# Zero products on TensorE from the start, and four input groups turned a step later on VectorE

**Profiler page.** The page is one execution under the profiler, slowest core; times in us unless marked ns, Lnnn a source line. Parts: engine busy times, 40 slices in busy tenths (PEclk is TensorE's granted clock), DMA queues, the critical chain, the costliest instruction groups (busy, mean ns, idle before and its releaser), DMA issues.

```text
span 231.9 us, 6120 instructions
## 1 busy us (share of the span) xinstructions
PE 209.9 (90%) x1811; PEld 204.4 (88%) x1811; DVE 174.0 (75%) x800; ACT 110.5 (48%) x401; POOL 99.7 (43%) x124
## 2 busy tenths in 40 slices
PE   1989999999999999996997999999999999989820
PEld 1879999999999999984996999999999999989710
DVE  0476798989898988788846687777777777625995
ACT  2334564646465656456136555555555555532100
POOL 6000015444545454557600366666666666650000
PEclk9999999999999999999799999999999999999995
DMA  4499794010111111111313343333333321108845
GB/s 125 92 221 223 219 320 123 28 47 23 39 36 38 36 41 35 38 47 48 104 52 79 91 109 101 84 103 85 99 92 87 88 61 48 38 3 277 277 105 123
DMA packets 37216, 22.52 MB, mean 97 GB/s; under 512 B 16485, under 2 KB 35567, under 8 KB 37184
## 3 DMA queue, kind: packets, MB, share of 16 engines
q1 hardware_dynamic: 31712, 14.82, 24.7%
q0 software_dynamic: 3168, 6.13, 8.1%
q10 hardware_dynamic: 2304, 1.19, 1.9%
HBM read 13.88 MB, written 8.70 MB: 97 GB/s over the span
## 4 chain that ended last, share of the span: by engine, by line
PE 84%; DVE 9%; issue 2%; DMA 2%; ACT 1%; ACTq 1%; DVEq 0%
PE tok_ps L623 11%; PE tok_ps L486 10%; PE y_ps L623 10%; PE uT_ps L632 5%; PE n_ps L632 5%; PE y_ps L506 5%; PE V_ps L451 5%; PE V_ps L453 4%; PE V_ps L464 3%; DVE h_all L967 3%; PE V_ps L563 2%; PE xtok_ps L441 2%; PE V_ps L459 2%; PE y_ps L507 2%; PE xsT_ps L434 2%; DVE h_all L971 2%
## 5 line engine op out<-in xcount | busy, mean ns | idle before, releaser
L395 POOL DMA_INDIRECT routed<-send,slot_all x46 | 44.2, 961 | 66.5 <-ACT send L697 31.1
L400 POOL DMA_INDIRECT results<-yo,xg x53 | 52.0, 981 | 39.6 <-issue 24.0
L940 DVE COPY w_now<-w_all 128x768 f32 x53 | 39.0, 737 | 0.2 <-issue 0.2
L623 PE MATMUL tok_ps<-xgT,w_now 128*128 128x128 f32 x216 | 28.7, 276 | 0.8 <-DVE w_now L940 0.8
L651 ACT ACTIVATE XT<-V_ps 128x128 f32<-128x128 f32 x46 | 12.8, 277 | 32.3 <-PE V_ps L464 23.9
L623 PE MATMUL y_ps<-xgT,w_now 128*128 128x128 f32 x208 | 27.5, 275 | 0.0
L623 PEld LDWEIGHTS tok_ps<-xgT,w_now 128*128 128x128 f32 x216 | 26.3, 192 | 1.0 <-ACT xgT L651 1.0
L486 PE MATMUL tok_ps<-wT,xT 128*128 128x128 f32 x184 | 26.7, 289 | 0.0
L623 PEld LDWEIGHTS y_ps<-xgT,w_now 128*128 128x128 f32 x208 | 25.3, 192 | 0.0
L486 PEld LDWEIGHTS tok_ps<-wT,xT 128*128 128x128 f32 x184 | 23.3, 198 | 0.0
L862 DVE TENSOR_TENSOR hid<-act_h,tok_ps 128x256 f32<-128x256 f32 x30 | 12.6, 421 | 11.2 <-ACT act_h L731 9.8
(11 more groups left out here) (172 smaller groups left out, 512.0 us busy)
## 6 DMA issues: line engine op xcount, KB each, us to landing
xg<-routed SPq DMA_DIRECT2D x53, 66.0 KB, 1.9
xin<-in_x_dram SPq DMA_DIRECT2D x16, 128.0 KB, 3.0
w_all<-in_L_ffn_w_dram SPq DMA_DIRECT2D x2, 1024.0 KB, 8.0
xin<-results SPq DMA_DIRECT2D x5, 384.0 KB, 4.9
w_all<-in_L_ffn_w_dram SPq DMA_DIRECT2D x2, 512.0 KB, 10.4
xin<-results SPq DMA_DIRECT2D x2, 512.0 KB, 6.6
results<-yo,xg POOLq DMA_INDIRECT x53, 2.3
routed<-send,slot_all POOLq DMA_INDIRECT x46, 2.3
```

The costliest lines, as they stand in the source:

```text
L395: pool.indirect_dma_start(out=routed, out_offset=bass.IndirectOffsetOnAxis(ap=slot_all[:, k, j:j + 1], axis=0), in_=send[:, k, j, :], in_o ...
L400: pool.indirect_dma_start(out=results, out_offset=bass.IndirectOffsetOnAxis(ap=xg[:, k % XR, D:D + 1].bitcast(I32), axis=0), in_=yo[:, k % ...
L623: ins = pe.matmul(up_ps[t.index % 2][:, q * P:(q + 1) * P], w_now[:, t.index % 3, q * P:(q + 1) * P], xgT[:, t.index % 4, :], start=True, ...
L940: dve.tensor_copy(w_now[:, k % 3, :], w_all[:, bass.ds(expert(k, words), 1), :].rearrange("p a h -> p (a h)")).then_inc(S.w_placed, 1)
```

**Starting point.**

- median of 3 runs: 234.58 us (233.6 to 235.38)
- the profiled execution: its time, its span: 233.68 us, 231.9 us
- TensorE products, weight loads (busy, share of the span): 209.9 us (90%), 204.4 us (88%)
- VectorE, ScalarE, GpSimd: 174.0 us (75%), 110.5 us (48%), 99.7 us (43%)
- mean granted clock of TensorE: 0.979

**Computes.**

```python
h = _L0_tok_ref(x, tok_W, tok_b)                 # patches of 16 steps x 32 features, stride 8: (32, 92, 128)
h = h + _L0_attn_ref(_layernorm(h), init_states, A, B, C, D)
h = h + _L0_ffn_ref(_layernorm(h), gate_w, biases, w1, w3, w2, sw1, sw3, sw2)

# _L0_tok_ref
patches = x[:, idx, :].reshape(B, n_patches, PATCH_LEN * C)
return jnp.einsum('bpf,df->bpd', patches, W) + b

# _L0_attn_ref: states X_t = X_(t-1) A + u_t B for four heads of 64, by a scan over the 92 patches,
# each state scaled by its largest magnitude, times e^2
y = jnp.matmul(x, C) + jnp.matmul(u, D)

# _L0_ffn_ref
shared = jax.nn.silu(xt @ sw1) * (xt @ sw3) @ sw2
scores = xt @ gate_w.T
_, idx = jax.lax.top_k(scores + biases, K)       # K = 2 of 8
out = jnp.einsum('te,etd->td', comb, y) + shared
```

**Change tried.** VectorE first sets a tile of 128x512 bf16 to zero. TensorE multiplies it by itself nine times before the weights' transposes and once behind them, into a PSUM bank that is overwritten later. On VectorE the turn of an input group becomes a function of its own; in steps 1 to 5 it no longer closes the step before: the third tile's group is turned at the end of step 2 instead of step 1, the fourth to sixth at the end of steps 3, 4 and 5, each behind the normed rows of that step, and the seventh right after the sixth, as before at the end of step 5.

```diff
--- before.py
+++ after.py
@@ -101,6 +101,7 @@
             return ctx.enter_context(nc.semaphore(name))
 
 
+        idle_in = sb("idle_in", [P, 512], BF16)
         ident = sb("ident", [P, P])
         iota8 = sb("iota8", [P, E])
         tri = sb("tri", [P, P], BF16)
@@ -220,7 +221,7 @@
         routed = nc.dram_tensor("routed", [E * REGION + P, RW], F32, kind="Internal").ap()
         results = nc.dram_tensor("results", [2 * TOKENS, D], F32, kind="Internal").ap()
 
-        names = ("waits_passed w_loaded w_turned tok_b_loaded small_loaded late_loaded table_warm consts_made ad_zeroed ident_zeroed ident_made x0_loaded gate_loaded "
+        names = ("waits_passed idle_made w_loaded w_turned tok_b_loaded small_loaded late_loaded table_warm consts_made ad_zeroed ident_zeroed ident_made x0_loaded gate_loaded "
                  "set_done set_copied set_vec "
                  "tok_done uT_done even_done odd_done xtok_done xsT_done y_done nT_done gate_done rank_done "
                  "xT_ready uT_copied even_copied odd_copied xsT_copied nT_copied std1_ready std2_ready "
@@ -403,11 +404,19 @@
 
         @block.tensor
         def _(pe):
+            def idle_products(n):
+
+                for _ in range(n):
+                    pe.matmul(rows_bank[:, :], idle_in[:, 0:P], idle_in[:, :], start=True, stop=True)
+
+            pe.wait_ge(S.idle_made, 1)
+            idle_products(9)
             pe.wait_ge(S.ident_made, 1)
             pe.wait_ge(S.w_turned, 2)
             for q in range(2 * NH):
                 ins = pe.transpose(tok_ps[:, q * P:(q + 1) * P], w_turned[:, q * P:(q + 1) * P], ident[:])
             ins.then_inc(S.set_done, 1)
+            idle_products(1)
 
             def turn_small():
                 pe.wait_ge(S.small_loaded, 16 * 3)
@@ -751,13 +760,22 @@
 
         @block.vector
         def _(dve):
+            dve.memset(idle_in[:], 0.0).then_inc(S.idle_made, 1)
             dve.wait_ge(S.w_loaded, 16)
             for h in range(2):
                 dve.tensor_copy(w_turned[:, h * CH:(h + 1) * CH].rearrange("d (s g f) -> d s g f", s=NH, g=STEPS),
                                 w_raw[:, h * CH:(h + 1) * CH].rearrange("d (g s f) -> d s g f", s=NH, g=STEPS)).then_inc(S.w_turned, 1)
             dve.wait_ge(S.consts_made, CONSTS)
 
-            def step(rnd, s, while_counting=None):
+            def turn_x(t):
+
+                n0, n1 = (0 if t.index == 0 else 4 * t.index + 1), 4 * t.index + 5
+                group = [n1 <= end for _, end in X_GROUPS].index(True)
+                dve.wait_ge(x_loaded[group], 16 * STEPS)
+                dve.transpose(xT[:, :, n0 * B:n1 * B].rearrange("p q (n b) -> p n q b", b=B),
+                              xin[:, n0:n1, :].rearrange("p n (q f) -> p n q f", q=NH)).then_inc(S.xT_ready, 1)
+
+            def step(rnd, s, while_counting=None, turn_after=True):
 
 
                 ln1, ln2, srt, cho, mx = (tile(rnd, s, lag) for lag in (2, 6, 8, 7, 4))
@@ -837,25 +855,26 @@
                 if t := cho:
                     wait_alone(dve, S.top_ready, t.index + 1)
                     dve.max_index(top_i[:], top_b[:], biased[:]).then_inc(S.topi_ready, 1)
-                if t := tile(rnd, s, -1):
-                    n0, n1 = (0 if t.index == 0 else 4 * t.index + 1), 4 * t.index + 5
-                    group = [n1 <= end for _, end in X_GROUPS].index(True)
-                    dve.wait_ge(x_loaded[group], 16 * STEPS)
-                    dve.transpose(xT[:, :, n0 * B:n1 * B].rearrange("p q (n b) -> p n q b", b=B),
-                                  xin[:, n0:n1, :].rearrange("p n (q f) -> p n q f", q=NH)).then_inc(S.xT_ready, 1)
+                if turn_after and (t := tile(rnd, s, -1)):
+                    turn_x(t)
 
             step(0, -1)
             dve.wait_ge(S.tok_b_loaded, 16)
             step(0, 0)
-            step(0, 1)
-            step(0, 2)
+            step(0, 1, turn_after=False)
+            step(0, 2, turn_after=False)
+            turn_x(Tile(0, 2, RING))
 
             dve.wait_ge(S.x0_loaded, 16)
             for q in range(NPAIR):
                 ins = dve.tensor_copy(XT[:, RING - 1, q, P - B:P], x0[:, q:q + 1].to_broadcast([P, B]))
             ins.then_inc(S.set_vec, 1)
             dve.wait_ge(S.gate_loaded, 16 * 2)
-            unrolled_steps(step, 3, TILES + 6)
+            for s in range(3, 6):
+                step(0, s, turn_after=False)
+                turn_x(Tile(0, s, RING))
+            turn_x(Tile(0, 6, RING))
+            unrolled_steps(step, 6, TILES + 6)
 
             def gate_hidden(turn, ps_bank, done):
 
```

**Predicted.** The prediction took a TensorE start-up chain to bound the first 12 us, and gapless TensorE work everything from 20 us. Its sum was 234.58 - 1.7 + 0.2, about 233.1 us, range 231.4 to 234.7.

**After the run.** The edit hardly moved the run time (-0.46%).

The changed kernel takes 233.33 us (median of 20 runs, 232.52 to 234.48) against 234.69 us (20 runs) before: ratio 0.9954, 95% interval 0.9935 to 0.9973, a gain of about 0.5%, clear of the noise and under 1%. The medians lie 1.36 us apart, the means 1.09 us. The profiled execution took 232.69 us (before 233.68), its span is 230.9 us (before 231.9).

The account below looks back on a forecast made before the run.

Parts of the forecast that it names:

- VectorE, held by the third input group, would eat the gain without the new order: In the head, VectorE holds the first sum until the third group has landed, at 9.56 us; the reordering removes this.
- The saving of up to 1.7 us: In the head, from 6.36 to 10.25 us, TensorE's 3.89 us would be 2.2 us at its later rate.
- The 0.2 us for the gate's weights: In the head, 0.2 us taken off the saving because these weights may land later than TensorE wants them.
- The head's sum: Start-up chain on TensorE: up to 1.7 us saved, less 0.2 us for the gate's weights.
- the lead travels to the end: From 20 us on TensorE has no gap, so a shorter head shifts all that follows by about that amount.
- the zeros fill time in which TensorE waits anyway: At the start of the head, the zero products run before 4.9 us, while TensorE waits anyway.
- the groups turned later would be ready in time: In the steps behind the first norm, input groups turned later are still ready about a step before their products.

**Why the prediction was right, and where it was off.**

The main cause of the 0.5% is a head shorter by 1.1 us, and it takes both parts of the change. The first norm needs two things that came ready almost together: ScalarE free of its copies of the squared matrices, which wait for TensorE, and VectorE's sum of the first tile, which stood in VectorE's queue behind the third input group. All times in us from the start of the span:

| kernel | first tile's eight products took | squares end | VectorE's first sum | root of the first norm | first state product |
|---|---|---|---|---|---|
| before | 1.91 | 10.25 | 9.93 | 10.78 | 12.42 |
| zero products alone | 1.13 | 8.72 | 10.02 | 10.85 | 12.47 |
| new order alone | 1.92 | 10.15 | 8.91 | 10.68 | 12.53 |
| both (the change) | 1.16 | 9.06 | 8.42 | 9.68 | 11.29 |
| both, gate's loads issued earlier | 1.13 | 8.72 | 8.09 | 9.25 | 10.88 |

- **That VectorE, held by the third input group, would eat the gain without the new order** was right: with the zeros alone the first state product stayed at 12.47 us and the time at 1.0021 of before (0.9989 to 1.0052). The counterpart, which the prediction did not say, holds too: the new order alone gave 0.9991 (0.9963 to 1.0020).
- **The saving of up to 1.7 us**, from 3.89 us of TensorE's work at the faster rate, was a little high. In the run with the gate's loads earlier, TensorE began the small transposes at 6.36 us, exactly as before, and the squares ended at 8.72 instead of 10.25 us: 1.53 us. The shortfall lies at the start of that stretch: the first tile's products began only 0.14 us earlier than before (6.92 against 7.06 us); with the zeros alone, where they also began at 6.92 us, the trace names ScalarE's copy of the transposed weights as what they waited for.
- **The 0.2 us for the gate's weights**, taken off because they might land later than TensorE wants them, was the term that was mis-sized. ScalarE issues their loads behind the copy of the transposed weights, the second load, the biases, took 2.55 us to land, and TensorE, which waits for both, could transpose the weights only at 9.35 us. With the loads issued earlier the first state product came at 10.88 instead of 11.29 us, so this wait cost 0.41 us. The changed kernel also began its small transposes later, at 6.79 us, but that is not the cause: with the third group alone turned later they began at 6.32 us, the gate's weights came at 9.35 us again and the first state product at 11.30 us.
- **The head's sum** was therefore 1.53 - 0.41 = 1.12 us instead of 1.7 - 0.2 = 1.5; the changed kernel's trace shows 1.13 us at the first state product and 1.12 us at 21 us, close to the 1.09 us between the mean times. That the medians lie 1.36 us apart, nearer to the forecast, is luck: the executions of either kernel spread over about 2 us.
- **That the lead travels to the end** held almost fully: 1.12 us were left at 109 us and 0.96 at the end. The 0.17 us went at 109 to 113 us, where TensorE comes out of a pause at the lower clock.
- **That the zeros fill time in which TensorE waits anyway** was nearly right. The nine ended at 5.28 us and not before 4.9, so the transposes began 0.19 us later, and with them ScalarE's copy (6.17 against 6.01 us) and the gate's loads: up to 0.16 us of the 0.41 us may be the zeros' own, which no run separates.
- **That the groups turned later would be ready in time** was right: the third group was turned at 10.81 us and multiplied at 12.73 us. The later turn even helps beyond the third group: with only that one moved, VectorE waited 2.15 us for the fifth, and the head was 0.40 us longer at 21 us, though the times (0.9944, 0.9902 to 0.9986) can't show that.

That it is the row of zero products, and not merely having a first product, that makes the real products fast is shown by the run with one zero product: its first tile's products took 1.91 us from 7.07 us, and with the ten zeros and VectorE's order as before 1.13 us from 6.92 us, with the same loads under way. The Trainium skill, "TensorE: Matmul & The Clock Gate", Part 1, says that an idle TensorE runs at half its clock by default and that activity releases it. The traces agree in the durations: 1.91 against 1.06 us for the same eight products, a factor of 1.8. The record of the granted clock does not show the head's change of rate, but a later stretch of the kernel before shows what the lower level costs. Behind pauses of 1.18 and 0.43 us the record reads 0.50 there, which is 1.2 of 2.4 GHz, and eight products of the same shape took 1.91 us, as in the head (a row of the timeline, and one of the busy times by stretch: PE, PEld, DVE, ACT, POOL, granted clock, DMA share, GB/s):

```profile
110.94 1.91 PE L563 MATMUL rows_bank<-nT_all,sw 128*128 128x128 f32 x8
...
110.00:112.00 2.00, 2.00 (x9) 2.00 (x10) 1.76 (x10) 0.33 (x1) 1.39 (x3) 0.50 0.15 51
```

So the head's slow rate is that of the lower level; at which moment the clock rose there, only the durations tell.

**What to carry to other kernels.**

Before a start-up chain is sped up, list everything its first consumer waits for, on every engine: where two waits end within a few tenths of a microsecond, removing either alone can be worth nothing, as here (1.0021 and 0.9991 of the time before), and a run of each part by itself shows it. Then follow the chain of the changed kernel once more, because the next wait is usually short of the whole saving; here it was a 4 KB load issued behind a copy, and issuing it earlier was worth another 0.4 us of head. An in-order engine that waits for a transfer holds all the ready work behind it, so put the wait behind that work if its product is needed only a step later.

**What was not expected of the hardware.**

- The record of the granted clock reads 1.00 from the start in the traces of before and after, also where products took nearly twice their later time (1.91 against 1.06 us). In the head the durations, not this record, show the rate.
- With the zeros alone the clock fell again in the head. TensorE had paused 0.76 us for the gate's weights and 0.71 us for VectorE's sum; then the record, at 1.00 until 12 us, went to 0.50. Busy times of that kernel by stretch (stretch, its length, PE, PEld, DVE, ACT, POOL, granted clock, DMA share, GB/s):

```profile
12.00:14.00 2.00, 1.54 (x10) 1.53 (x10) 1.31 (x7) 0.57 (x3) 0.00 (x0) 0.74 0.91 206
14.00:16.00 2.00, 2.00 (x11) 2.00 (x11) 0.45 (x1) 0.28 (x1) 0.00 (x0) 0.50 1.02 228
```

  This profiled execution took 237.09 us; three of that kernel's twelve took 236.9 us or more, at a mean granted clock of 0.962 or 0.963, while none of the 30 executions of the kernel before that were measured beside it took over 235.74 us. In the other two no trace shows where the clock fell.
- The moment at which the products became fast differs between executions: in the two kernels without zeros the second tile's products, begun at 10.38 and 10.28 us, took 1.26 and 1.69 us.
- The load of `b_sb`, the recurrence's matrix B, was issued at 2.48 or 2.49 us in every kernel. TensorE began the small transposes, which need it, at 6.25 to 6.38 us in six traces, that of the kernel before among them, but waited for it until 6.79 us in the changed kernel's. It cost nothing there, since the gate's weights came later still (9.35 us).
